# Reading bf16 part stacks back from DRAM in 48-partition transfers with other block orders

### Which function is being tuned?

```python
h = _L0_tok_ref(x, L0_tok_w, L0_tok_b)                       # keep 525 of 750 tokens
h = h + _L0_attn_ref(_layernorm(h), Wq, Wk, Wv, Wo, proj)    # 12 heads, head size 16
h = h + _L0_ffn_ref(_layernorm(h), w_router, ...)
# in _L0_attn_ref, per sequence and head:
data_dash = jnp.einsum('bhsd,md->bhsm', data_normalizer * data, proj)
# in _L0_ffn_ref, per sequence and head:
attn = jax.nn.softmax(jnp.einsum('bhqd,bhkd->bhqk', q, k) * scale, axis=-1)
```

### What was edited?

`part_d` holds the blocks of a stack one under another, so that one read-back fills 48 partitions (three blocks). For pq, pk and sk only the three parts are written, in the order 0, 1, 2, and read twice, and the first once more: these stacks now have the order of `PART_B`. For sa all seven blocks of `PART_A` are written and read. `proj_k` takes the order of `PART_A`. A stack's read-back is three transfers (48, 48 and 16 partitions) where it was seven of 16. It begins when all parts of the stack are in DRAM, where each part had its own semaphore.

```diff
-        part_d = [nc.dram_tensor(f"part_d{i}", [NPART, C, KP], BF16).ap() for i in range(4)]
+        part_d = [nc.dram_tensor(f"part_d{i}", [2, SK if i == 2 else NPART * DH, H // 2 * KP], BF16).ap()
+                  for i in range(4)]
...
-                    for i, part in enumerate(PART_B):
+                    for i, part in enumerate(PART_A):
                         sp.dma_start(proj_k[DH * i:DH * (i + 1), :], pj_b[:, part, :]).then_inc(s["pj_out"], 16)
...
-        away_sem = [[sem(f"q_away{i}{k}") for k in range(NPART)] for i in range(4)]
+        away_sem = [sem(f"q_away{i}") for i in range(4)]
...
-                        sp.dma_start(part_d[i][part].rearrange("(g p) c -> p g c", g=2),
-                                     src[:, part, :, :]).then_inc(away_sem[i][part], 16)
-
-                    def back(i, part):
-
-                        sp.wait_ge(away_sem[i][part], 16)
-                        dst, order = ((pq, PART_A), (pk, PART_A), (sa, PART_A), (sk, PART_B))[i]
-                        for r, k in enumerate(order):
+                        for r, k in enumerate(PART_A if i == 2 else range(NPART)):
                             if k == part:
-                                sp.dma_start(dst[DH * r:DH * (r + 1), :, :].rearrange("d (g h) c -> d g (h c)", g=2),
-                                             part_d[i][part].rearrange("(g d h) c -> d g (h c)", g=2, d=DH)).then_inc(
-                                    q[("stack_q", "stack_k", "stack_b", "stack_b")[i]], 16)
+                                sp.dma_start(
+                                    part_d[i][:, DH * r:DH * (r + 1), :].rearrange("g d (h c) -> (d h) g c", c=KP),
+                                    src[:, part, :, :]).then_inc(away_sem[i], 16)
+
+                    def back(i):
+
+                        sp.wait_ge(away_sem[i], 16 * (BLOCKS if i == 2 else NPART))
+                        dst, n = (pq, pk, sa, sk)[i], NPART * DH
+                        for r, m in ((0, n), (n, n), (2 * n, DH)):
+                            lo = r if i == 2 else 0
+                            sp.dma_start(dst[r:r + m, :, :].rearrange("p (g h) c -> p g (h c)", g=2),
+                                         part_d[i][:, lo:lo + m, :].rearrange("g p c -> p g c")).then_inc(
+                                q[("stack_q", "stack_k", "stack_b", "stack_b")[i]], 16)
...
                         away(0, 1, "mid", 2)
-                        back(0, 0)
                         away(0, 2, "lo", 2)
+                        back(0)
                         yield AT["v"]
                         away(1, 0, "sq", 4)
-                        back(0, 1)
                         away(1, 1, "mid", 4)
-                        back(0, 2)
-                        back(1, 0)
                         away(1, 2, "lo", 4)
-                        back(1, 1)
-                        back(1, 2)
+                        back(1)
...
-                        back(2, 0)
                         away(2, 2, "lo_b", 2)
+                        back(2)
                         yield EARLY + 6
                         away(3, 0, "hi_b", 4)
-                        back(2, 1)
                         away(3, 1, "mid_b", 4)
-                        back(2, 2)
-                        back(3, 0)
                         away(3, 2, "lo_b", 4)
-                        back(3, 1)
-                        back(3, 2)
+                        back(3)
...
-                                    pe.wait_ge(q[("stack_q", "stack_k")[i]], 16 * BLOCKS)
+                                    pe.wait_ge(q[("stack_q", "stack_k")[i]], 16 * NPART)
...
-                                pe.wait_ge(q["stack_b"], 16 * BLOCKS * 2)
+                                pe.wait_ge(q["stack_b"], 16 * NPART * 2)
...
-                                for sem_ in away_sem[2]:
-                                    act.wait_ge(sem_, 16)
+                                act.wait_ge(away_sem[2], 16 * BLOCKS)
```

More of the change, by code:

```diff
@@ L275, in _ @@
                     sp.wait_ge(s["setup"], 1)
-                    for i, part in enumerate(PART_B):
+                    for i, part in enumerate(PART_A):
                         sp.dma_start(proj_k[DH * i:DH * (i + 1), :], pj_b[:, part, :]).then_inc(s["pj_out"], 16)
-                    sp.wait_ge(s["pj_out"], 16 * len(PART_B))
+                    sp.wait_ge(s["pj_out"], 16 * BLOCKS)
                     sp.wait_ge(s["w_in"], 16 * LOADS)
```

### What does the profiler show before the change?

How to read it: one execution, slowest core, us unless ns; L and a number is a source line. 1 busy time by engine, 2 the same in 40 slices (tenths; PEclk the granted TensorE clock), 3 DMA queues, 4 the chain that set the end, 5 groups by cost and what they waited for, 6 DMA issues and landing times. The chain is left out here.

```text
span 1992.9 us, 25786 instructions
## 1 busy us (share of the span) xinstructions
PE 1408.3 (71%) x9552; PEld 960.0 (48%) x9552; DVE 1051.1 (53%) x3125; ACT 607.4 (30%) x1513; POOL 423.9 (21%) x281
## 2 busy tenths in 40 slices
PE   0006537698778976897769867897779876883697
PEld 0004325456555564555545555555555655553445
DVE  3642074455636662656545562666455564566271
ACT  0002203154214613253315522351315431450243
POOL 3751322121203112302203120401221120310000
PEclk9997557589676977599766977598758966696789
DMA  2624017100450018001620036001800053000500
GB/s 114 156 69 90 2 35 136 29 2 28 88 92 3 10 40 158 2 2 43 107 60 2 27 63 118 2 10 36 154 11 1 27 104 76 3 19 9 82 1 10
DMA packets 48709, 100.62 MB, mean 50 GB/s; under 512 B 12578, under 2 KB 34895, under 8 KB 47736
## 3 DMA queue, kind: packets, MB, share of 16 engines
q1 hardware_dynamic: 42668, 89.46, 22.6%
q0 software_dynamic: 4608, 4.66, 0.9%
q10 hardware_dynamic: 1300, 4.70, 0.6%
HBM read 70.50 MB, written 27.32 MB: 49 GB/s over the span
## 5 line engine op out<-in xcount | busy, mean ns | idle before, releaser
L1302 DVE TENSOR_REDUCE mxh<-ps 105x1 f32<-105x263 f32 x960 | 357.4, 423 | 319.7 <-PE ps L798 313.2
L798 PE MATMUL ps<-sk,sa 112*105 112x263 bf16 x960 | 295.8, 391 | 114.0 <-DMA sk<-part_d 89.6
L1013 ACT ACTIVATE pT<-ps 105x263 f32<-105x263 f32 x960 | 306.5, 397 | 191.9 <-PE ps L823 189.3
L798 PEld LDWEIGHTS ps<-sk,sa 112*105 112x105 bf16 x960 | 136.0, 161 | 256.7 <-issue 129.9
L823 PE MATMUL ps<-sa,sk 115*105 115x263 bf16 x960 | 228.8, 313 | 12.6 <-ACT pT L1013 6.8
L650 PE MATMUL ps<-yT_nd,w_s 96*128 96x263 f32 (+3 forms) x640 | 202.9, 482 | 11.5 <-ACT gT_w L914 6.7
L1267 DVE SCALAR_TENSOR_TENSOR unread<-fk_nd,pr,tie 105x525 bf16<-105x525 f32 x160 | 180.5, 1196 | 20.4 <-issue 17.6
L640 PE MATMUL ps<-ident,xn 105*96 105x105 f32 x160 | 27.0, 329 | 213.9 <-PEq L1346 180.4
L650 PEld LDWEIGHTS ps<-yT_nd,w_s 96*128 96x128 f32 (+3 forms) x640 | 141.4, 228 | 54.6 <-issue 19.4
L823 PEld LDWEIGHTS ps<-sa,sk 115*105 115x105 bf16 x960 | 122.8, 136 | 89.8 <-ACT pT L1013 79.3
L837 PE MATMUL ps<-pT,va 105*32 105x263 f32 x1920 | 139.6, 410 | 5.1 <-ACT pT L1013 5.1
(11 more groups left out here) (158 smaller groups left out, 1821.0 us busy)
## 6 DMA issues: line engine op xcount, KB each, us to landing
pq<-part_d SPq DMA_DIRECT2D x56, 197.2 KB, 6.2
pk<-part_d SPq DMA_DIRECT2D x56, 197.2 KB, 7.9
sa<-part_d SPq DMA_DIRECT2D x56, 197.2 KB, 6.1
sk<-part_d SPq DMA_DIRECT2D x56, 197.2 KB, 6.4
part_d<-work SPq DMA_DIRECT2D x48, 197.2 KB, 6.1
fk_nd<-prob_row SPq DMA_DIRECT2D x8, 861.3 KB, 5.2
part_d<-gT_w SPq DMA_DIRECT2D x24, 197.2 KB, 5.4
part_d<-pT SPq DMA_DIRECT2D x24, 197.2 KB, 7.3
```

The costliest lines, as they stand in the source:

```text
L798: pe.matmul(ps[0:TP, a_bank["s1", item], 0:n], sa[0:SK, h, cols(t)], sk[0:SK, h, W2C * half:W2C * half + n], start=True, stop=True).then_i ...
L1013: act.activation(pT[:, n % 2, i % GH, W2C * half:W2C * (half + 1)], ps[0:TP, a_bank["s2", 2 * i + half], 0:W2C], ACT.Exp, scale=DH ** -0.5 ...
L1302: dve.tensor_reduce(mxh[:, h, t, half:half + 1], ps[0:TP, a_bank["s1", item], 0:W2C - half], AX.X, ALU.max).then_inc(q["s1_free"], 1)
```

### What were the times without the change?

| | before |
|---|---|
| median of 3 runs | 1977.71 us (1975.48 to 1982.4) |
| profiled execution's own time | 1994.69 us |
| its span | 1992.9 us |
| mean granted clock of TensorE | 0.768 |
| PE / DVE / ACT busy | 1408.3 (71%) / 1051.1 (53%) / 607.4 (30%) us |
| queue of the SyncE transfers (q1) | 42668 packets, 89.46 MB, 22.6% of 16 engines' span |
| written to HBM | 27.32 MB |

### What was predicted before the run?

DMA work building the stacks bounds the kernel. Faster read-backs, less added writes and turns, make a 39.5 us chain to sk's landing; 1.5 us won a round, 12 us in all, from 1977.7 gives 1965 us, range 1915 to 2025.

### What happened to the run time?

Run time went up by 2.3%.

The changed kernel takes 2024.47 us (median of 4 runs, 2011.78 to 2028.66) against 1978.71 us: ratio 1.0227, 95% interval 1.0181 to 1.0273, so it is slower by about 46 us.

The account below looks back on a forecast made before the run.

Parts of the forecast that it names:

- What bounds the stage: Step 0 of the window attention: TensorE waits for sk's landing, 89.6 us in all; changes to it go in nearly one to one.
- The rate of the read-backs: Stack read-backs: 48 partitions reach 250 to 300 GB/s, so a stack takes 5.3 us in place of 7.7 us.
- the charges on the other side: On the DMA queue: sa's four added writes, 3.2 us, and turns where the queue runs empty, about 2 us each.
- The sum's landing of sk: Chain from q's last part at about 758 us: 39.5 us, so sk lands at 797.5 to about 794, against 796.9 before.
- its four steps: The chain's four read-backs 21.2 us, k's writes 2.4, sa's writes 5.5, sk's writes 2.4, four landings 8.
- the sum's slow end: Landing of sk at the slow end of the predicted 250 to 300 GB/s: 797.5 us.
- What 48 partitions were measured against: Read-backs of before, 786 to 790 us: 16-partition reads alone keep the engines 1.02 busy at 180 GB/s.
- The added writes: Stack stage: four writes of 197.2 KB added for sa cost 3.2 us.
- The turns: Where a read-back waits for all parts of its stack, the queue runs empty, about 2 us each time.
- The way to the other side: Read-backs no faster than 180 GB/s: 7.7 us each, landing about 7 us later, 2034 us; slower by over 0.3% 0.38.
- the 1.5 us won: Landing of sk: net gain taken per round, 12 us in all.

### Why was the prediction wrong in direction, and where it held?

**The main cause.** A transfer that fills three blocks at once needs all three parts in DRAM first, so the change gathers the writes of a stack ahead of its reads, and that costs more than the width brings. The kernel before with only the new order and waits, 16-partition reads kept, took 2092.96 us, 5.5% over the time before (3.5% the order, 1.9% the wait for the last landing). The 48-partition transfers won about 4.3 points of this back (to 1.0115, in a kernel that leaves out the added writes and with them the products of different parts), and the four added writes of sa cost 1.1 points again: together the measured 2.3%. It shows as TensorE's wait for sk at the first step of the window attention, which grew from 89.6 to 138.3 us over eight rounds; the median time grew by 45.8 us.

**What bounds the stage: right.** The prediction held that a later landing of sk goes into the round nearly one to one. 48.7 us more wait and 45.8 us more in the medians bear that out. The two profiled executions by themselves do so less well: they are 17 us apart, with TensorE 21 us less busy in the second.

**The rate of the read-backs: the step that failed.** The prediction took 250 to 300 GB/s for 48 partitions, from a load and a store that span 105 partitions, so 5.3 us in place of 7.7 us a stack, 9.6 us won a round. With nothing else in flight and the engines fully busy, the three transfers into sk ran at 177 to 199 GB/s over the eight rounds of the changed kernel, and at 169 to 183 GB/s with the added writes left out. A stack is 1.41 MB, so by the first figures it took 7.1 to 8.0 us: against the old order next to nothing was won, and the charges on the other side stayed. The Trainium skill, in "SBUF — State Buffer", section "Door 1: The DMA port swizzle", says that the rate follows the number of SBUF ports that the partitions reach, that partitions 0 to 31 and 0 to 63 reach the same eight of sixteen, and gives 196 GB/s for 0 to 63 in a 1 MiB transfer. By its table of ports the transfer into partitions 0 to 47 reaches eight of them, and the one into 48 to 95 reaches ports of both halves; it has a rate for neither. The measured 177 to 199 GB/s lie near its 196; no run here separates the two transfers.

**The sum's landing of sk missed by less than its terms did, by luck.** The sum runs from the landing of q's last part to that of sk. In the changed kernel's round the starts of the read-backs and the first matmul give its four steps: 12.1 us from pq's to pk's read-back (9.7 in the sum), 15.0 to sa's (12.8), 12.6 to sk's (9.7) and 10.7 to the matmul (7.3), together 50.4 us where the sum had 39.5. If all four read-backs ran at the rates of sk's, they account for 7 us or more of these 10.9 us, an estimate from the rates above. But the sum starts at 758 us, where q's last part lands in the old order, behind read-backs of the first parts. With no read-back ahead of it, it landed at 751.7 us, 6.3 us earlier. So the matmul came at 802.1 us, only 4.6 us after the 797.5 of the sum's slow end. And 5.3 us a stack is not that slow end, but about 260 GB/s.

**What 48 partitions were measured against: right for the old order, from a window misread.** The prediction took 180 GB/s for the 16-partition reads from 786 to 790 us, as a stretch in which only they run. From 788 us on writes run too (most of the packets are then under 2 KB):

```profile
DMA packets 87, 0.35 MB, mean 177 GB/s; under 512 B 30, under 2 KB 31, under 8 KB 87
DMA packets 187, 0.37 MB, mean 183 GB/s; under 512 B 34, under 2 KB 148, under 8 KB 187
```

The first line is 786 to 788 us, almost all reads, at 177 GB/s, so the figure holds, though it rests on 2 us. In the new order the same 16-partition reads ran at 109 to 137 GB/s. So against the old order the width is worth next to nothing, and against its own order much: changing the width back in the changed kernel cost 4.45 points, some 88 us. The Trainium skill, in the same section, has 104 GB/s for 16 partitions at 1 MiB. The newly ordered reads, several in flight at a time, lie somewhat over it, and those of before are far over it; the measurement decides.

**The added writes: right.** 3.2 us a round were forecast; leaving the four writes of sa out won 1.1%, 22 us or 2.8 us a round.

**The turns: counted, and of the right order of size.** The prediction had 2 us for each place where the queue runs empty. At the turn before sk's read-back, from 789 to 794 us, the DMA shares of 0.35 and 0.63 leave about 2.5 us idle. With sk's writes moved ahead of sa's read-back the wait for sk fell by 2.6 us a round (138.3 to 117.4 us); that is a net figure, as it takes one turn away and starts sa's read-back 2.2 us later.

**The way to the other side: that is what came.** The prediction named it: reads no faster than 180 GB/s, the landing 7 us later, 2034 us. Measured were 2024.47 us. By its own terms the step was too small, though: four stacks at 2.4 us more are 9.6 us, less the 1.5 us won, so about 8 us a round and 2043 us. It gave slower a chance of 0.38 and faster 0.47, for the sake of the estimate drawn from 105-partition transfers.

### What carries over to other kernels?

Before reads are merged into a wider transfer, ask what the merged one must wait for. Small reads that start while the next part is still being made filled the queue here while the writes landed; gathering them cost 5.5% and the width gave 4.3 points back. Take the rate of a transfer from rows of transfers over the same partitions and in the same surroundings, not from the best rows of the trace. And copies made only to let a read be wide are paid on the same queue: 6.5 MB more (95.92 against 89.46 MB on the queue) cost 22 us.

### What did the runs show of the hardware that was not expected?

The same 16-partition transfers of 197.2 KB ran at 177 GB/s at full share when they were issued between writes and with reads of two stacks in flight, and at 109 to 137 GB/s when seven of one stack were issued in one go, even where each waited for its own part alone. Which parts of sk follow one another makes no difference that shows: the changed kernel with narrow reads takes them in the order 0, 1, 2, 0, 1, 2, 0, the two others in the order 0, 0, 0, 1, 1, 2, 2, and all are as slow. Over the span the engines were busy for 450 us with the first order and for 503 us (24.4% of 2060.3 us) with the second, with the same bytes. It may be that in the mixed order the engines work on different transfers, and so on different partitions, at a time; no run tested that, and it stays open.

TensorE's work that starts earlier may end no earlier. In both kernels the granted clock stood at its lower level (1.2 GHz) from 752 to 766 us of the round shown (0.51 before, 0.50 in the changed kernel), after waits of TensorE for ScalarE of 3.18 and 3.25 us. The 32 float32 projections from the masked tokens began at 761.84 us in the kernel before and took 9.23 us. In the changed kernel they began at 760.66 us, had more of their time at the lower level, took 10.52 us, and ended within 0.2 us of the others.
